# Constants in one packed load, softmax weights in PSUM, and accumulating DMAs in the depthwise convolution of a two-layer kernel

## The diff under test

- Ten small loads of constants become one packed load, and the tap weights of both layers are loaded packed.
- In stage a the centre product of each GpSimd tile is made by GpSimd itself; three of its eight other products are added by an accumulating DMA from a buffer `sent`, half of them made by GpSimd and half by ScalarE. The other five are added by GpSimd as before. Tiles 2, 3 and 5 instead of 0, 1 and 2 have their last tap added by GpSimd. The order of work on SyncE, ScalarE and GpSimd is new; VectorE's is the same.
- The norms are computed at the end of stage a. The logits are kept negated, and the thresholds of the top-k are found from the smallest side, in four rounds of eight instead of five. `scaled`, `expd`, `masked`, `shares` and `mixed` lie in PSUM. The diagonal matrices are made by ScalarE.
- In stage p x is loaded two chunks ahead instead of four.

```diff
@@ constants @@
+CONSTANTS = {"identity": P, "group": P, "lead_taps": 9, "edges": len(BOUNDARIES), "temperature": PAIRS, "gains": len(TOPK)}
+HIDDEN = {"taps": 9 * T, "filter_mean": T}
...
@@ first stage, scalar @@
-                act.dma_start(group_avg[:], group_in).then_inc(consts_loaded, 16)
-                act.dma_start(identity[:], identity_in).then_inc(consts_loaded, 16)
-                with nc.allow_non_contiguous_dma(reason="a few hundred numbers"):
-                    act.dma_start(lead_taps[:], wdw0[LEAD * P:(LEAD + 1) * P]).then_inc(consts_loaded, 16)
-                    act.dma_start(edges[:], edges_in).then_inc(consts_loaded, 16)
-                    tv = temperature.rearrange("(p s) a b -> s (a b) p", s=2)
-                    for s in range(2):
-                        act.dma_start(temp[s * SLOT:(s + 1) * SLOT], tv[s].to_broadcast([SLOT, PAIRS])).then_inc(consts_loaded, 16)
-                    for i, a in enumerate((a1, a2, a3, a4)):
-                        act.dma_start(gains[:, i:i + 1], a.rearrange("(a b) -> a b", a=1).to_broadcast([P, 1])
-                                      ).then_inc(consts_loaded, 16)
+                act.dma_start(consts[:], consts_in).then_inc(consts_loaded, 16)
+                act.dma_start(taps[:].rearrange("p t k -> p (t k)"), taps_in).then_inc(weights_loaded, 16)
...
@@ stage a @@
-            POOL_TAPS = len(DVE_TAPS)
+            POOL_TAPS = CHAIN
+            SHARED, WITH_VECTOR = [2, 3, 5], 2
+            SENT = [(1, 2), (0, 0), (0, 1), (0, 2), (1, 0), (1, 1)]
+            SENT_BACK = [(1, 2)]
+            SENT_BY_POOL = [(0, 0), (0, 1), (1, 0)]
+            LINKS = 3
+            SENT_BUFFERS = 3
+            ADDED = [(0, 6), (1, 3), (0, 7), (1, 4), (2, 5), (1, 5), (1, 6), (1, 7), (0, 3), (2, 2), (0, 4), (2, 3), (0, 5)]
+            ADDED_BACK = [(0, 6), (1, 3), (0, 7), (1, 4), (2, 5), (1, 5), (1, 6), (1, 7)]
...
-            POOL_CENTRE_AT = {6: 0, 16: 1}
-            PRODUCT_AT = {6: [(2, 0, 0)], 7: [(0, 0, 0)], 8: [(0, 1, 0)], 9: [(2, 1, 0)], 10: [(0, 2, 0)], 11: [(0, 3, 0)],
-                          12: [(2, 2, 0)], 13: [(0, 4, 0)], 14: [(0, 5, 0), (0, 6, 0)], 15: [(0, 7, 0)],
-                          16: [(1, 0, 0)], 17: [(1, 1, 0)], 0: [(1, 2, 1)], 1: [(1, 3, 1), (1, 4, 1)],
-                          2: [(1, 5, 1)], 3: [(1, 6, 1)], 4: [(1, 7, 1)]}
+            PRODUCT_AT = {0: [(0, 7, 1)], 1: [(1, 4, 1)], 2: [(2, 5, 1)], 3: [(1, 5, 1)], 5: [(1, 6, 1)], 9: [(1, 7, 1), (0, 3, 0), (2, 2, 0)], 12: [(0, 4, 0), (2, 3, 0)], 14: [(0, 5, 0)], 17: [(0, 6, 0), (1, 3, 0)]}
+            SENT_AT = {7: [(0, 2, 0)], 15: [(1, 1, 0), (1, 2, 0)]}
...
@@ stage a, gpsimd @@
+                def pool_centre(c, e):
+                    if not 0 <= c < C:
+                        return
+                    t = POOLED[e]
+                    pool.wait_ge(u_written, c * STEPS + 2 * ORDER.index(t) + 2)
+                    after(pool, v_stored[e], c * 16)
+                    nc.gpsimd.tensor_scalar(image(pool_y[:, e]), shifted(t, FIRST_TAP), taps[:, t, FIRST_TAP:FIRST_TAP + 1], 0.0,
+                                            ALU.mult, ALU.add).then_inc(pool_centred[e], 1)
+                def make(c, e, i):
+                    if not 0 <= c < C:
+                        return
+                    n, t, tap = sends.index((c, e, i)), POOLED[e], DVE_TAPS[i]
+                    pool.wait_ge(u_written, c * STEPS + 2 * ORDER.index(t) + 2)
+                    wait_free(pool, n)
+                    nc.gpsimd.tensor_scalar(image(sent[:, n % SENT_BUFFERS]), shifted(t, tap), taps[:, t, tap:tap + 1], 0.0,
+                                            ALU.mult, ALU.add).then_inc(sent_by_pool, 1)
+                def send(c, e, i):
+                    if not 0 <= c < C:
+                        return
+                    n = sends.index((c, e, i))
+                    if i == 0:
+                        pool.wait_ge(pool_centred[e], c + 1)
+                    else:
+                        pool.wait_ge(sent_added[e], (c * LINKS + i) * 16)
+                    pool.wait_ge(sent_by_pool if (e, i) in SENT_BY_POOL else sent_by_scalar, made[c, e, i] + 1)
+                    pool.dma_start(pool_y[:, e], sent[:, n % SENT_BUFFERS], accum_op=ALU.add).then_inc(sent_added[e], 16)
+                def add(c, e, i):
+                    if not 0 <= c < C:
+                        return
+                    n = added[c, e, i]
+                    if i == LINKS:
+                        pool.wait_ge(sent_added[e], (c + 1) * LINKS * 16)
+                    else:
+                        pool.wait_ge(pooled, added[c, e, i - 1] + 1)
+                    pool.wait_ge(products, n + 1)
+                    nc.gpsimd.tensor_tensor(pool_y[:, e], pool_y[:, e], product[:, n % PRODUCTS], ALU.add).then_inc(pooled, 1)
+                def share(c, d):
+                    if not 0 <= c < C:
+                        return
+                    n = added[c, WITH_VECTOR, d]
+                    pool.wait_ge(late_taps, (c * KT + d + 1) * LATE)
+                    pool.wait_ge(products, n + 1)
+                    nc.gpsimd.tensor_tensor(y[:, d % 2], y[:, d % 2], product[:, n % PRODUCTS], ALU.add).then_inc(pooled, 1)
+                    pool.wait_ge(pooled, n + 1)
+                    pool.sem_inc(y_ready, 1)
+                for c in range(C + 1):
+                    send(c - 1, 1, 2)
                     if c + 1 < C:
-                        split_low(c + 1)
-                    convolve(c, ADDED[early_ones:THIS_CHUNK])
-                convolve(C - 1, ADDED[THIS_CHUNK:])
+                        load_high(c + 1)
+                    add(c - 1, 0, 6)
+                    add(c - 1, 1, 3)
+                    add(c - 1, 0, 7)
+                    add(c - 1, 1, 4)
+                    share(c - 1, 5)
+                    pool_centre(c, 0)
+                    make(c, 0, 0)
+                    make(c, 0, 1)
+                    send(c, 0, 0)
+                    add(c - 1, 1, 5)
+                    split_low(c + 1, 0)
+                    send(c, 0, 1)
+                    add(c - 1, 1, 6)
+                    split_low(c + 1, 1)
+                    send(c, 0, 2)
+                    add(c - 1, 1, 7)
+                    split_low(c + 1, 2)
+                    make(c, 1, 0)
+                    pool_centre(c, 1)
+                    add(c, 0, 3)
+                    send(c, 1, 0)
+                    share(c, 2)
+                    add(c, 0, 4)
+                    send(c, 1, 1)
+                    share(c, 3)
+                    add(c, 0, 5)
...
@@ stage a, end of vector @@
+                dve.wait_ge(squared, C * KT)
+                nc.vector.reduce_sum(rn[:], squares[:], AX_X).then_inc(norm_step, 1)
+                dve.wait_ge(norm_step, 1)
+                nc.vector.tensor_scalar(ssq[:], rn[:], 1e-24, None, ALU.max).then_inc(norm_root, 1)
+                dve.wait_ge(norm_root, 2)
+                nc.vector.reciprocal(nt1[:], nt0[:]).then_inc(norm_step, 1)
+                dve.wait_ge(norm_step, 2)
+                nc.vector.tensor_tensor(nt0[:], nt1[:], nt1[:], ALU.mult).then_inc(norm_step, 1)
+                dve.wait_ge(norm_step, 3)
+                nc.vector.tensor_tensor(rn[:], nt0[:], ssq[:], ALU.mult).then_inc(norm_step, 1)
+                dve.wait_ge(norm_step, 4)
+                nc.vector.tensor_scalar(nt0[:], rn[:], -0.5, 1.5, ALU.mult, ALU.add).then_inc(norm_step, 1)
+                dve.wait_ge(norm_step, 5)
+                nc.vector.tensor_tensor(rn[:], nt0[:], nt1[:], ALU.mult).then_inc(norm_step, 1)
+                dve.wait_ge(norm_step, 6)
                 add_gram(C - 1)
...
@@ next stage, places @@
+            shares = banks[:, 4, 32:32 + K4 * PAIRS].rearrange("p (i r) -> p i r", i=K4)
+            mixed = banks[:, 4, 64:64 + within].rearrange("p (r j) -> p r j", j=HC)
             filter_ps = banks[:, 7, 0:CH]
             norm_ps, bias_ps = banks[:, 7, :], banks[:, 7, 16:16 + T]
             mix_ps = [banks[:, 2 + t, 0:CH] for t in range(T)]
+            scaled, expd = (banks[:, 3, i * PAIRS * HC:(i + 1) * PAIRS * HC].rearrange("p (r j) -> p r j", j=HC)
+                            for i in range(2))
+            masked = banks[:, 0:2, 0:2 * PAIRS * HC].rearrange("p b (i r j) -> p b i r j", i=2, j=HC)
...
@@ next stage @@
-            AHEAD = FIRST_FREE
+                     (hidden[:], hidden_in), (forward[:], forward_in), (inverse[:], inverse_in)]
+            LOADS = len(loads)
+            AHEAD = 2
...
@@ next stage, scalar and vector @@
-                act.wait_ge(t_root, 1)
-                nc.scalar.activation(nt0[:], ssq[:], ACT.Sqrt).then_inc(t_root, 1)
+                for t in range(T):
+                    nc.scalar.activation(k_diag[:, t, :], identity, ACT.Copy, scale=rn[:, T + t:T + t + 1]).then_inc(t_diag, 1)
...
+                    last = nc.scalar.activation(expd[:, n, :], negated[:, n, :], ACT.Exp, bias=least[:, n:n + 1], scale=-1.0)
...
```

(117 more changed lines are left out.)

187 lines of the change are left out of this document (88 added, 99 removed).

## The program it belongs to

```python
x = x + conv_attention(group_norm(x))
# conv_attention:
qkv = dwconv3x3(einsum('bchw,oc->bohw', x, w_qkv), w_dw)      # 1152 channels
q, k, v = heads(split(qkv))                                    # 8 heads of 48 channels
q, k = l2norm(q), l2norm(k)                                    # over the pixels
attn = einsum('bhcn,bhdn->bhcd', q, k) * temperature           # 48 x 48 for each head
for kk, a in zip([24, 32, 36, 38], [a1, a2, a3, a4]):
    p = softmax(where(attn >= kth_largest(attn, kk), attn, -inf))
    out = out + a * einsum('bhcd,bhdn->bhcn', p, v)
out = einsum('bchw,oc->bohw', out, w_proj)
```

## Baseline

| what | value |
|---|---|
| median of 3 executions | 1535.77 us (1532.89 to 1539.92) |
| the profiled execution | 1551.05 us, span 1549.3 us on its slowest core |
| spans of the 8 cores | 1539.8 to 1549.3 us |
| busy, share of the span | PE 81%, DVE 86%, ACT 74%, POOL 74% |
| 260 to 500 us (stage a) | of 240 us: PE 215.3, DVE 236.7, ACT 228.8, POOL 230.5 |
| 1060 to 1100 us (softmax) | of 40 us: PE 5.9, DVE 38.7, ACT 14.6, POOL 26.7; DMA share 1.02 and 1.00 |
| 1160 to 1200 us (stage p) | of 40 us: PE 40.0, DVE 34.6, ACT 25.2, POOL 25.8; DMA share 0.72 |
| longest DMAs, issue to landing | 1536 KB of x 7.2 to 26.3 us; 512 KB store of pool_y 3.1 us; 128 KB of u 2.2 us |

### Profiler output for the unedited kernel

How to read it: one execution, slowest core, us unless ns; L and a number is a source line. 1 busy time by engine, 2 the same in 40 slices (tenths; PEclk the granted TensorE clock), 3 DMA queues, 4 the chain that set the end, 5 groups by cost and what they waited for, 6 DMA issues and landing times. The chain is left out here.

```text
span 1549.3 us, 20584 instructions; the slowest of 8 cores (1539.8 to 1549.3 us)
## 1 busy us (share of the span) xinstructions
PE 1261.8 (81%) x7389; PEld 994.5 (64%) x7389; DVE 1328.6 (86%) x1366; ACT 1149.2 (74%) x1711; POOL 1145.0 (74%) x526
## 2 busy tenths in 40 slices
PE   0029779898898898998899989962599999898997
PEld 0028567676776676776677767742488888797773
DVE  3764799999999999999999999997998887216998
ACT  1014679999999998999998999984066556358874
POOL 2001789999999999999999999797176667328774
PEclk9999799999999999999999999975788888899997
DMA  7960342233233324224223331108667772000012
GB/s 213 336 202 1 101 137 87 84 132 103 90 108 107 125 72 142 86 72 147 87 100 115 102 128 34 59 28 233 213 207 241 221 224 80 1 1 1 37 41 87
DMA packets 97178, 177.58 MB, mean 115 GB/s; under 512 B 7908, under 2 KB 61236, under 8 KB 96948
## 3 DMA queue, kind: packets, MB, share of 16 engines
q1 hardware_dynamic: 88980, 152.13, 29.9%
q0 software_dynamic: 6000, 23.59, 4.9%
q10 hardware_dynamic: 2096, 0.54, 0.2%
HBM read 128.93 MB, written 31.59 MB: 104 GB/s over the span
## 5 line engine op out<-in xcount | busy, mean ns | idle before, releaser
L733 DVE SCALAR_TENSOR_TENSOR banks<-u,taps,banks 128x1024 f32<-128x1024 f32 x624 | 768.0, 1285 | 40.0 <-ACT banks L583 31.5
L687 POOL TENSOR_TENSOR pool_y<-pool_y,product 128x1024 f32<-128x1024 f32 x256 | 612.8, 2397 | 37.4 <-ACT product L583 14.2
L479 PE MATMUL banks<-x_high,wq_high 128*128 128x512 f32 x864 | 371.5, 430 | 0.0
L583 ACT ACTIVATE product<-u,taps 128x1024 f32<-128x1024 f32 x304 | 357.9, 1195 | 0.7 <-POOL pool_y L687 0.7
L479 PE MATMUL banks<-x_low,wq_high 128*128 128x512 f32 x864 | 353.3, 409 | 0.0
L479 PE MATMUL banks<-x_high,wq_low 128*128 128x512 f32 x864 | 352.4, 408 | 0.0
L565 ACT ACTIVATE u<-banks,bias 128x512 f32<-128x512 f32 (+1 forms) x256 | 183.2, 715 | 31.1 <-PE banks L479 30.0
L490 PE MATMUL banks<-identity,y 128*128 128x128 f32 x768 | 127.3, 291 | 96.8 <-ACT qkT L623 82.8
L479 PEld LDWEIGHTS banks<-x_high,wq_high 128*128 128x128 f32 x864 | 171.6, 199 | 39.3 <-ACT lead L558 3.6
L479 PEld LDWEIGHTS banks<-x_low,wq_high 128*128 128x128 f32 x864 | 169.7, 196 | 40.6
L479 PEld LDWEIGHTS banks<-x_high,wq_low 128*128 128x128 f32 x864 | 171.2, 198 | 31.8
(11 more groups left out here) (170 smaller groups left out, 1960.2 us busy)
## 6 DMA issues: line engine op xcount, KB each, us to landing
a_x<-in_x SPq DMA_DIRECT2D x16, 1536.0 KB, 7.2
x<-in_x SPq DMA_DIRECT2D x16, 1536.0 KB, 10.9
st_x<-in_x SPq DMA_DIRECT2D x15, 1536.0 KB, 26.3
x_high<-in_x POOLq DMA_DIRECT2D x15, 1536.0 KB, 7.7
v_scratch<-pool_y SPq DMA_DIRECT2D x32, 512.0 KB, 3.1
p_loaded<-v_scratch SPq DMA_DIRECT2D x16, 1024.0 KB, 7.0
u<-u SPq DMA_DIRECT2D x88, 128.0 KB, 2.2
p_window<-lead_scratch SPq DMA_DIRECT2D x16, 640.0 KB, 8.4
```

Of the source, the lines that this page charges most:

```text
L479: last = nc.tensor.matmul(up[h], w[:, k, columns(t)], xp[:, c % 2, k, h * HALF:(h + 1) * HALF], start=(k == 0 and i == 0), stop=(k == T - ...
L583: return nc.scalar.activation(image(to), shifted(t, tap), ACT.Copy, scale=taps[:, t, tap:tap + 1])
L687: nc.gpsimd.tensor_tensor(to, to, product[:, n % PRODUCTS], ALU.add).then_inc(pooled, 1)
L733: nc.vector.scalar_tensor_tensor(image(to), shifted(t, tap), taps[:, t, tap:tap + 1], image(acc[d % 2]), ALU.mult, ALU.add).then_inc(done, 1)
```

## Measured

The kernel now needs 2.8% less time.

The changed kernel takes 1496.47 us (median, 1495.81 to 1496.81) beside 1537.85 us of the kernel before (1532.89 to 1552.3): ratio 0.9715, 95% interval 0.9649 to 0.9782. The forecast was 1520 us, with 1506 to 1546 as its range. So the direction is right and the size is not: 41 us were gained where 16 were forecast. Executions in which one die ran over 1% longer than the other at a lower clock, or that took over 1.5% longer than the fastest of their kernel, are left out of every ratio in this document.

A forecast was written before the change was run, and what follows sets the result against it. The prediction took VectorE to bound stage a, VectorE's softmax chain to hold up TensorE, and TensorE to bound what follows; 1536 - 19 (softmax) + 4 (end of stage a) - 1 (constants) = 1520 us, range 1506 to 1546.

The forecast's parts named there:

- Softmax, 18 to 19 us: In the softmax, where TensorE waits for VectorE: PSUM operands and shorter work gain about 21 us, less 2.6 for two window taps.
- Thresholds, comparisons and products: In the softmax: thresholds 4.3 us and comparisons 9.6 us become about 3; the merged products gain 1.2 us.
- The logits: In the softmax: with operands and results in PSUM they fall from 4.3 us to 1.
- the fused comparisons: In the softmax: sixteen short fused operations, about 3 us, replace thresholds of 4.3 us and comparisons of 9.6 us.
- "I expect nothing here": In stage a VectorE sets the pace with 45 taps per chunk, so freeing ScalarE and GpSimd gains nothing.
- GpSimd stays below VectorE's pace while a DMA lands in 5 us: In stage a: GpSimd stays below VectorE's 58 us per chunk if each accumulating DMA lands in about 5 us.
- 4 us lost at the end of stage a: The last shared tile waits for a GpSimd addition and three more follow before the last store: 4 us lost.
- Constants, 0 to 1 us: Loads of constants and taps: a gain of 0 to 1 us, since the x loads end later.
- The earlier start is kept by TensorE: After the softmax TensorE is the bound, 40 of 40 us busy at 1160 to 1200, so an earlier start is kept.

## Looking back

### Why the prediction was too small

The forecast was 1520 us, the kernel takes 1496.5. The measured gain has two main causes of like size. The softmax chain lost 18.5 us (52.2 to 33.7 us from the last Gram sum to its result), because its operands moved to PSUM. Stage a lost 14.7 us net (943.2 to 928.5 us), where a loss of 4 us was forecast; this is the larger error. The packed constants add 4.5 to 8 us.

- **Softmax, 18 to 19 us: right, and for its main reason.** The reason was that small VectorE operations are slow beside GpSimd's additions when their operands lie in SBUF, and not when they lie in PSUM. Put alone into the old kernel this part gained 18 us (ratio 0.9883). With the five operands put back in SBUF the stretch took 52.8 us, as long as before: without the place, fewer rounds and fused operations gain nothing. Thresholds, comparisons and products went from 15.1 to 2.9 us, as costed (about 3). One step inside was wrong. The logits (4.3 to 1.0 us) were credited to PSUM, but they stayed at 0.37 us each with the operands in SBUF, because the two window taps now come after them and GpSimd's additions therefore start later. And the fused comparisons, costed as short, are short only in PSUM: sixteen took 2.9 us there and 22.4 us in SBUF.
- **"I expect nothing here", for stage a: the step that failed.** It was argued from 12.4 us of VectorE idle time between 260 and 1040 us, which leaves out the start, and it put even those 12.4 us at nothing. Up to VectorE's last tap, the first chunk went from 99.5 to 88.2 us, the second from 61.4 to 58.3, the next thirteen from 723.4 to 717.2: 20.6 us. In the first chunk VectorE's idle time fell from 35.3 to 25.7 us (median of the cores). Part of that is a queue: the addition that finishes the second tile stood in GpSimd's in-order queue behind a load of x and three splits, and TensorE, ScalarE and VectorE waited 7.5 to 9.8 us for it. Moving that one addition ahead in the old kernel gained 4.6 us of the first chunk (and 8 us of the time, ratio 0.9948); the change has the same effect by giving the tile wholly to VectorE. Another part is VectorE's wait for ScalarE's centre products, 26.6 us in the first chunk before and 23.3 after. The second chunk's 3.1 us are luck: four operations of 128x9 from SBUF to SBUF, which run only there, took 6.9 us before and 3.7 after beside GpSimd's operations, and the chunk without them takes 55 us in both. In the thirteen later chunks VectorE's idle time in waits of over 0.15 us fell from 5.4 us, nearly all of it behind ScalarE's centre products, to none, which is most of the 6.2 us. ScalarE's busy time fell from 379.9 to 345.5 of 400 us there, so less lateness of ScalarE is the likely cause, but no run isolated it from the rest of the stage a part.
- **GpSimd stays below VectorE's pace while a DMA lands in 5 us: right.** It landed in 4.9 us. With GpSimd additions in place of the DMAs the later chunks took 58.9 us instead of 55.2 and the kernel 1547 us: the DMAs are what the new order stands on. VectorE's chunk was put at 58 us in the prediction; it is 55.6 us before and 55.2 after.
- **4 us lost at the end of stage a: right in kind, a bit small.** It is 5.9 us (58.9 to 64.8 us for the last chunk up to the Gram sum). Some 1.7 us of it are the norms, which were counted only as a gain of the softmax (the softmax part alone lengthens this stretch by 1.7 us): two of their operations on six columns take 1.75 and 1.92 us beside GpSimd's additions.
- **Constants, 0 to 1 us: mis-sized.** They were taken as hidden behind the loads of x. Packed alone they gained 8 us (ratio 0.9946), and stage a started at 97.7 instead of 103.9 us. The loads of x themselves came earlier: in the first 40 us VectorE got data for 24 statistics operations with the small packets and for 36 without.
- **The earlier start is kept by TensorE: right.** At a clock of 1.00 stage p takes 210 to 212 us with the old and the new start. The sum with measured terms is 1537.9 - 18.5 - 20.6 + 5.9 - 4.5 - 1.0 = 1499 us, against 1496.5 measured. The 56 us between the two profiled spans are more than that since stage p ran at a granted clock of 0.81 in the one of before and at 1.00 in the one after. One kernel shows both on different cores of one execution, so it isn't counted as a gain; whether the new stage a makes the lower clock rarer stays open.

### What to carry to other kernels

Before an offloading change is costed at nothing because the pacing engine is 98% busy, look at the first chunks by themselves: an in-order queue that mixes a wait for a DMA with a small operation that others need can cost more there than in all later chunks. When VectorE runs small operations on a serial path beside GpSimd's additions, keep their inputs in PSUM, of two at least one, or start GpSimd's work later. Look for such operations outside the path that you are mending, too: four of 128x9 still cost 3.7 us at the head of the second chunk. Count packets as well as bytes: with some 2,400 fewer packets of under 512 bytes in the first 110 us, of the same 29.09 MB, the next stage started 6 us earlier.

### What the runs showed of the hardware

- A fused operation of 128x48 took 269 ns with one tensor input in SBUF and 1,469 ns with two, beside GpSimd additions. One tensor input in SBUF is not always harmless: copies of 128x4 and scalar products of 128x48 from SBUF to SBUF took 1.14 us each beside GpSimd additions, and the latter 0.37 us without them; a scalar product of 128x4 out of PSUM took 216 ns beside them. Top-8 searches on 128x48 took 197 ns in either case. Taps of 128x1024, which read one tensor from SBUF and one from PSUM, take 1,285 ns beside GpSimd additions, before and after.
- GpSimd makes a product of 128x1024 with one input in 1.1 to 1.3 us and a sum with two inputs in 2.4 us. With accumulating DMAs running, the same sums show 2,550 ns and the splits 2,862 ns (2,397 and 2,396 before, and 2,397 and 2,393 again with the DMAs replaced).
- An accumulating DMA of 512 KB between two SBUF tiles landed in 4.9 us, and its issue kept GpSimd for 0.95 us.
- The granted clock of 0.81 in stage p falls on some cores of an execution and not on others (154 against 172 matmuls in 40 us). It shows in the profiles of before, of the softmax part alone and of the constants alone. On the chip where the two parts ran alone, the slowest core had a mean clock below 0.92 in fifteen of fifteen executions with the old stage a and in four of eight with the new one. What sets it stays open.
